# Float32 coefficients as direct weights of the inverse column transform in a convolution plus Haar-wavelet kernel

## The diff under test

The rounded and the remainder copies of the inverse column transform are gone. inv_cols takes the float32 coefficients as weights out of the store itself, with one element in every 64 taken, and each of the two coefficient blocks multiplies a 128-column table of its own and writes its own 128 output columns. Since the coarse coefficients concern both halves, the two blocks' row on partition 0 is combined first into sum and difference: in place by VectorE for the rows of the coarse items (couple_sides), and for all other rows by way of a small tile `edge`, to which partition 0's rows are brought by DMA, combined on VectorE (combine_edge), and returned by DMA, four times per image. The store's axes are reordered, the spectrum copy is split in two (its first half reversed), and the inverse units come one step earlier in the list.

```diff
@@ -65,13 +65,24 @@
         end = last_forward_step(b)
         for j in range(2 * UNITS):
             fwd_at[end - 63 + j] = b * 2 * UNITS + j
-            inv_at[end + 8 + j] = b * 2 * UNITS + j
+            inv_at[end + 7 + j] = b * 2 * UNITS + j
         for j in range(ITEMS - 1):
             item_at[end - 27 + j] = b * 2 * ITEMS + j
             item_at[end + 6 + j] = b * 2 * ITEMS + ITEMS + 1 + j
         for j in range(2):
             item_at[end + 4 + j] = b * 2 * ITEMS + ITEMS - 1 + j
     return fwd_at, inv_at, item_at
+
+
+def edge_schedule():
+
+    load_at, turn_at = {}, {}
+    for b in range(BATCH):
+        end = last_forward_step(b)
+        for n, last_item in enumerate((end - 12, end + 3, end + 21, end + 36)):
+            load_at[last_item + 2] = (b, n)
+            turn_at[last_item + 2 if n % 2 else last_item + 3] = (b, n)
+    return load_at, turn_at
 def conv_wavelet_kernel(nc, x, net_tab, bias,
@@ -91,10 +104,10 @@
         def sem(name):
             return ctx.enter_context(nc.semaphore(name))
-        coef = sb("coef", [P, 2, NBLK, 2 * ITEMS, CH, 2])
+        coef = sb("coef", [P, 2, NBLK, 2 * ITEMS, 2, CH])
         rows_fwd = sb("rows_fwd", [P, P])
         fwd = sb("fwd", [P, NBLK, SIDE])
-        inv = sb("inv", [P, NBLK, SIDE], f32r)
+        inv_half = sb("inv_half", [P, NBLK, P])
         inv_blk = sb("inv_blk", [P, P], f32r)
         mix = sb("mix", [P, PAR * CH])
         v_sb = sb("v_sb", [P, 2 * ITEMS, 16])
@@ -108,10 +121,11 @@
         spec = sb("spec", [P, 2, 2, SIDE])
         mixed = sb("mixed", [P, 3, 1024])
         signs = sb("signs", [P, 3, 1024], bf16)
-        turned = sb("turned", [P, 2, 2, 2, NBLK, P], f32r)
         cols = sb("cols", [P, 2, 2, 2, SIDE], f32r)
         done = sb("done", [P, RING, 2, SIDE])
         pair_sum = sb("pair_sum", [P, NBLK, CH])
+        edge = sb("edge", [2 * ITEMS, 4, 2 * CH])
+        edge_sum = sb("edge_sum", [1, 2, 4 * CH])
         norm_sb = mixed[:, 0, :].rearrange("p (a b) -> p a b", b=16)
         arg = mixed[:, 1, 0:256]
@@ -216,6 +231,27 @@
                 _, _, cp = unit_place(u)
                 after(sp, conv_psum, u - 1)
                 sp.dma_start(toep_y[:, u % 2, :, :], toeplitz_of(1, cp, 0)).then_inc(y_loaded[u % 2], 16)
+
+            def edge_rows(n, block):
+
+                h, part = divmod(n, 2)
+                a = 2 + part * 2 * (ITEMS // 2)
+                e = 2 * ITEMS if part else a + 2 * (ITEMS // 2)
+                return coef[0:1, h, block, a:e, :, :].rearrange("p g a c -> p g (a c)"), e - a
+
+            def load_edge(b, n):
+                h, part = divmod(n, 2)
+                sp.wait_ge(thresholded, b * 2 * ITEMS + (h * (ITEMS + 1) + (ITEMS // 2, ITEMS - 1)[part]))
+                after(sp, edge_back, 32 * (4 * b + n))
+                for block in range(NBLK):
+                    src, rows_n = edge_rows(n, block)
+                    sp.dma_start(edge[0:rows_n, block, :], src).then_inc(edge_loaded, 16)
+
+            def return_edge(b, n):
+                sp.wait_ge(edge_ready, 4 * b + n + 1)
+                for block in range(NBLK):
+                    dst, rows_n = edge_rows(n, block)
+                    sp.dma_start(dst, edge[0:rows_n, 2 + block, :]).then_inc(edge_back, 16)
             def keep_conv(u):
                 sp.wait_ge(conv_ready, u + 1)
@@ -248,6 +284,10 @@
                     store(inv_at[step - 2])
                 if step + 4 in inv_at:
                     load_resid(inv_at[step + 4])
+                if step in edge_load_at:
+                    load_edge(*edge_load_at[step])
+                if step in edge_back_at:
+                    return_edge(*edge_back_at[step])
             for s in range(RING):
                 sp.wait_ge(stored[s], 16 * len(range(s, N_UNITS, RING)))
@@ -314,9 +354,9 @@
                 after(pe, spec_ready, users(spec_bank, k))
                 for g in range(2):
                     o = g * SIDE
-                    four = [coef[:, h, m, 2 * q:2 * q + 2, :, g].rearrange("p g c -> p (g c)") for m in range(NBLK)]
-                    mm(ps[:, spec_bank(k), o:o + EDGE], four[0], fwd[:, 0, 0:EDGE], start=True, stop=False, skip_group_check=True)
-                    last = mm(ps[:, spec_bank(k), o + SIDE - EDGE:o + SIDE], four[1], fwd[:, 1, SIDE - EDGE:SIDE],
+                    two_rows = [coef[:, h, m, 2 * q + g, :, :].rearrange("p a c -> p (a c)") for m in range(NBLK)]
+                    mm(ps[:, spec_bank(k), o:o + EDGE], two_rows[0], fwd[:, 0, 0:EDGE], start=True, stop=False, skip_group_check=True)
+                    last = mm(ps[:, spec_bank(k), o + SIDE - EDGE:o + SIDE], two_rows[1], fwd[:, 1, SIDE - EDGE:SIDE],
                               start=False, stop=True, skip_group_check=True)
                 last.then_inc(spec_psum, 1)
@@ -333,13 +373,17 @@
                 last.then_inc(mix_psum, 1)
             def inv_cols(v):
-                pe.wait_ge(turned_ready, v + 1)
+                b, h, cp = unit_place(v)
+                if h == 0:
+                    pe.wait_ge(split_ready, b + 1)
+                else:
+                    pe.wait_ge(thresholded, (b + 1) * 2 * ITEMS)
+                pe.wait_ge(edge_back, 32 * (4 * b + 2 * h + 2))
                 after(pe, cols_ready, users(cols_bank, v))
                 for c in range(2):
-                    for part in range(2):
-                        for m in range(NBLK):
-                            last = mm(ps[:, cols_bank(v), c * SIDE:(c + 1) * SIDE], turned[:, v % 2, part, c, m, :], inv[:, m, :],
-                                      start=(part, m) == (0, 0), stop=(part, m) == (1, NBLK - 1))
+                    for m in range(NBLK):
+                        last = mm(ps[:, cols_bank(v), (c * NBLK + m) * P:(c * NBLK + m + 1) * P],
+                                  coef[:, h, m, :, :, 2 * cp + c].rearrange("p g a -> p (g a)"), inv_half[:, m, :], start=True, stop=True)
                 last.then_inc(cols_psum, 1)
             def inv_rows(v):
@@ -380,14 +424,16 @@
             def take_coef(u):
                 _, h, cp = unit_place(u)
                 act.wait_ge(coef_psum, u + 1)
-                after(act, turned_ready, u + 1 - 2 * UNITS)
-                nc.scalar.copy(coef[:, h, :, :, 2 * cp:2 * cp + 2, :].rearrange("p b g c r -> p c (b g) r"),
-                               ps[:, B_COEF, :].rearrange("p (c n r) -> p c n r", c=2, r=2)).then_inc(coef_ready, 1)
+                after(act, cols_psum, u + 1 - 2 * UNITS)
+                nc.scalar.copy(coef[:, h, :, :, :, 2 * cp:2 * cp + 2].rearrange("p b g a c -> p (b g a) c"),
+                               ps[:, B_COEF, :].rearrange("p (c n) -> p n c", c=2)).then_inc(coef_ready, 1)
             def take_spec(k):
                 act.wait_ge(spec_psum, k + 1)
                 after(act, mix_psum, k - 1)
-                nc.scalar.copy(spec[:, k % 2, :, :].rearrange("p r q -> p (r q)"), ps[:, spec_bank(k), :]).then_inc(spec_ready, 1)
+                src = ps[:, spec_bank(k), :].rearrange("p (r q) -> p r q", r=2)
+                nc.scalar.copy(spec[:, k % 2, :, 0:P], src[:, :, P - 1::-1])
+                nc.scalar.copy(spec[:, k % 2, :, P:SIDE], src[:, :, P:SIDE]).then_inc(spec_ready, 1)
             def sign_and_size(k):
                 act.wait_ge(scaled, k + 1)
@@ -395,16 +441,6 @@
                 nc.scalar.activation(signs[:, k % 3, :], mixed[:, k % 3, :], ACT.Sign)
                 nc.scalar.activation(mixed[:, k % 3, :], mixed[:, k % 3, :], ACT.Abs).then_inc(size_ready, 1)
-            def turn_high(v):
-                b, h, cp = unit_place(v)
-                if h == 0:
-                    act.wait_ge(split_ready, b + 1)
-                else:
-                    act.wait_ge(thresholded, (b + 1) * 2 * ITEMS)
-                after(act, cols_psum, v - 1)
-                nc.scalar.copy(turned[:, v % 2, 0, :, :, :].rearrange("p c b (g r) -> p c (b g) r", r=2),
-                               coef[:, h, :, :, 2 * cp:2 * cp + 2, :].rearrange("p b g c r -> p c (b g) r")).then_inc(turned_high, 1)
-
             def cols_to_high(v):
                 act.wait_ge(cols_psum, v + 1)
                 after(act, done_psum, v - 1)
@@ -415,8 +451,6 @@
                     cols_to_high(inv_at[step - 1])
                 if step - 2 in fwd_at:
                     take_coef(fwd_at[step - 2])
-                if step + 1 in inv_at:
-                    turn_high(inv_at[step + 1])
                 if step in item_at:
                     sign_and_size(item_at[step])
                 if step + 2 in item_at:
@@ -502,10 +535,28 @@
                 dve.wait_ge(steps, 2 * b + 2)
                 V.tensor_copy(coarse[0], pair_sum[:, :, :]).then_inc(ready, 1)
+            def combine_edge(b, n):
+                rows_n = 2 * (ITEMS // 2 - n % 2)
+                dve.wait_ge(edge_loaded, 32 * (4 * b + n + 1))
+                V.tensor_tensor(edge[0:rows_n, 2, :], edge[0:rows_n, 0, :], edge[0:rows_n, 1, :], ALU.add)
```

(65 more changed lines are left out.)

## The computation

```python
# layer 0, per channel (all in float32)
k = einsum('ijk,imk->ijmk', hx, hy)            # outer product of two 256-tap filters
y = irfft2(rfft2(x) * rfft2(k) / n)[:256, :256]   # causal convolution by k
x = y + x * bias
# layer 1
f1 = haar2d(x)
for i in range(2):
    f4 = einsum('bchw,oc->bohw', f1 * v[i], conv_w[i])
    acc += sign(f4) * relu(abs(f4) - tau[i])
out = haar2d(acc, inverse=True) + x
```

## Baseline

| | before |
|---|---|
| median of three runs | 2019.08 us |
| profiled execution, its own time | 2017.82 us |
| its span | 2016.0 us |
| TensorE matmul busy | 1887.8 us (94%) |
| TensorE weight loads busy | 1748.7 us (87%) |
| VectorE busy | 1234.1 us (61%) |
| ScalarE busy | 1203.6 us (60%) |
| GpSimd busy | 1211.9 us (60%) |
| mean granted TensorE clock | 0.986 of full speed |
| DMA queue, share of 16 engines' span | 68.7% |

### One profiled run, no edit

How to read it: one execution, slowest core, us unless ns; L and a number is a source line. 1 busy time by engine, 2 the same in 40 slices (tenths; PEclk the granted TensorE clock), 3 DMA queues, 4 the chain that set the end, 5 groups by cost and what they waited for, 6 DMA issues and landing times.

```text
span 2016.0 us, 41770 instructions
## 1 busy us (share of the span) xinstructions
PE 1887.8 (94%) x15888; PEld 1748.7 (87%) x15888; DVE 1234.1 (61%) x1586; ACT 1203.6 (60%) x1796; POOL 1211.9 (60%) x772
## 2 busy tenths in 40 slices
PE   5889999899999999999999999999999999977677
PEld 4779999899999999899999999899999999866655
DVE  2223555766655556866665655776674565688875
ACT  1233555666656566676755656666665665666754
POOL 0001555767655665876664566776673656699985
PEclk9999999899999999999999999999999999989989
DMA  5887776476787887466688878466678888423257
GB/s 171 236 248 223 215 211 198 124 213 218 216 288 237 247 239 238 152 214 209 221 262 259 243 241 241 152 212 213 219 237 274 248 234 249 154 74 105 95 174 234
DMA packets 288514, 425.18 MB, mean 211 GB/s; under 512 B 24896, under 2 KB 156352, under 8 KB 288320
## 3 DMA queue, kind: packets, MB, share of 16 engines
q1 hardware_dynamic: 288320, 422.51, 68.7%
HBM read 287.93 MB, written 134.48 MB: 210 GB/s over the span
## 4 chain that ended last, share of the span: by engine, by line
PE 79%; POOL 10%; DMA 7%; DVE 2%; ACT 1%; issue 1%; SPq 0%; ACTq 0%; DVEq 0%
PE ps L331 11%; PE ps L284 11%; PE ps L293 10%; PE ps L304 10%; PE ps L341 9%; PE ps L318 7%; PE ps L283 6%; PE ps L295 5%; PE ps L319 5%; DMA img<-in_x 4%; PE ps L349 4%; POOL mixed L531 4%; POOL turned L544 3%; DMA out<-done 2%; POOL coef L538 2%; DVE conv L466 1%
## 5 line engine op out<-in xcount | busy, mean ns | idle before, releaser
L531 POOL TENSOR_TENSOR mixed<-mixed,t_sb 128x1024 f32<-128x1024 f32 x256 | 496.5, 1939 | 353.8 <-ACT mixed L396 353.7
L544 POOL TENSOR_TENSOR turned<-coef,turned 128x512 fp32r<-128x512 f32 x256 | 400.3, 1564 | 437.3 <-ACT turned L405 437.3
L466 DVE SCALAR_TENSOR_TENSOR conv<-img,bias_sb,ps 128x256 f32<-128x256 f32 x512 | 223.3, 478 | 321.0 <-PE ps L295 320.8
L411 ACT CAST cols<-ps 128x512 fp32r<-128x512 f32 x256 | 149.8, 585 | 420.4 <-PE ps L341 419.8
L481 DVE SCALAR_TENSOR_TENSOR mixed<-mixed,signs 128x1024 f32<-128x1024 f32 x256 | 367.9, 1437 | 33.8 <-POOL mixed L531 33.5
L284 PE MATMUL ps<-toep_x,img 128*128 128x128 f32 x2048 | 339.0, 278 | 24.1 <-DMA img<-in_x 16.4
L331 PE MATMUL ps<-mix,spec 64*128 64x128 f32 x4096 | 300.7, 286 | 55.1 <-DVE mixed L474 52.0
L331 PEld LDWEIGHTS ps<-mix,spec 64*128 64x128 f32 x4096 | 252.4, 189 | 90.2 <-issue 52.2
L538 POOL TENSOR_TENSOR coef<-mixed 128x512 f32<-128x512 f32 x256 | 328.7, 1284 | 1.3 <-DVE mixed L481 1.3
L493 DVE TENSOR_TENSOR done<-ps,done 128x512 f32<-128x512 f32 x256 | 176.1, 688 | 247.5 <-PE ps L349 240.6
L341 PE MATMUL ps<-inv,turned 128*128 128x256 f32 x2048 | 308.4, 293 | 14.1 <-POOL turned L544 13.8
(11 more groups left out here) (34 smaller groups left out, 2209.9 us busy)
## 6 DMA issues: line engine op xcount, KB each, us to landing
toep_y<-taps_dram SPq DMA_DIRECT2D x256, 256.0 KB, 4.6
conv_dram<-conv SPq DMA_DIRECT2D x256, 256.0 KB, 5.0
img<-in_x SPq DMA_DIRECT2D x128, 512.0 KB, 5.6
done<-conv_dram SPq DMA_DIRECT2D x256, 256.0 KB, 4.7
out<-done SPq DMA_DIRECT2D x256, 256.0 KB, 4.6
img<-in_x SPq DMA_DIRECT2D x128, 256.0 KB, 4.1
toep_x<-taps_dram SPq DMA_DIRECT2D x128, 256.0 KB, 3.9
toep_x<-taps_dram SPq DMA_DIRECT2D x128, 128.0 KB, 3.3
```

The lines of the kernel that those rows point to most:

```text
L531: G.tensor_tensor(v, v, t_sb[:, h * ITEMS + q, :].unsqueeze(2).to_broadcast([P, 16, CH]), ALU.subtract).then_inc(diff_ready, 1)
L544: G.tensor_tensor(turned[:, v % 2, 1, :, :, :].rearrange("p c b (g r) -> p c (b g) r", r=2), coef[:, h, :, :, 2 * cp:2 * cp + 2, :].rearra ...
```

## Forecast, written ahead of the run

TensorE was taken to bound most of the kernel, and GpSimd the last image while items run. The terms 12 - 15 + 25 + 5 gave 27 us less, so 1992 us, range 1965 to 2018 us.

## On the chip

The edit cost 7.9% of the run time.

The change made the kernel slower: 2179.4 us median (2176.37 to 2180.89, 4 runs) against 2020.46 us, a ratio of 1.0788 with a 95% interval of 1.0763 to 1.0812. That is 159 us more, where 27 us less was forecast. From here on "before" is the kernel before and "after" is the changed kernel. Later sections compare with 2019.98 us, the median of all 13 runs of before.

What follows compares the result with a forecast made beforehand.

Steps and rivals of the forecast that it cites:

- four float32 products of 128 columns, the form of haar_rows, which takes 0.89 us: Where TensorE is the limit: new inv_cols priced at 0.89 us against 0.95 us, about 12 us less over 192 units.
- edge trips: Twice per image VectorE waits on a DMA, and inv_cols at the second half: 3 to 5 us per image, about 15 us.
- The rival: inv_cols weights at a stride of 64 load slower: 0.2 us per unit, about 50 us, near 2040 us; slower outcomes 0.10.
- both waits: VectorE for a DMA just issued, 4 to 5 us a transfer; inv_cols for the way back at the second half's start.
- The new form of inv_cols: Where TensorE is the limit: 0.06 us less in each of 192 units, about 12 us.
- the steps with items: Last image, while items still run: 0.8 us off each of 31 steps, 25 us less.
- the earlier start: Last image: the inverse starts earlier, 2 us less.
- the steps behind them: Last 32 steps, TensorE busy 17.71 of 20 us, stores on the chain: 3 us less.
- The mechanism given for the steps with items: Last image: GpSimd, busy 50.00 of 50 us, loses turn_low's 2.25 us a step; VectorE is next at some 4.5 us.

## Looking back

### Why the prediction was wrong

The main cause of the measured 159 us is the stride at which the new inverse column transform (inv_cols) reads its weights. The coefficient store keeps the 64 channels innermost, so the 128 weights of a channel lie 64 float32 values apart. Eight instructions of inv_cols took 1.75 us in the changed kernel, 0.95 us in the one before, and 0.89 us when the changed kernel took its weights from 128 neighbouring values of a table and was otherwise left alone. That one edit brought the kernel from 2179.4 to 2016.9 us. In a series of bare products ahead of the kernel's work, with no other engine busy, 24 products took 5.36 us with weights of the store at a stride of 1 and 10.55 us at 64.

**The step that failed: "four float32 products of 128 columns, the form of haar_rows, which takes 0.89 us".** The prediction priced inv_cols at the price of a neighbour, the forward row transform, with the same type, shape and count, and took 12 us off. The neighbour's weights are contiguous, and those of inv_cols are not; the same products cost twice as much, 1.75 us. Beside the forward work of 192 units TensorE is nearly always the limit, so 0.86 us a unit came through whole: where the edge trips were left out, the stage with forward work ended at 1904.8 us with strided weights and at 1741.3 us with contiguous ones, 163.5 us apart. A row may be taken as a price only if the access pattern also matches.

**The rival was named and mis-sized.** As the way to a slower kernel the prediction gave just this stride, with 0.2 us a unit, about 50 us, and an end near 2040 us, and it gave all outcomes slower by over 0.5% a chance of 0.10. Measured was 0.80 us a unit over the kernel before (1.75 against 0.95 us), and nothing in the old profile gave the 0.2 us. The prediction itself noted that weight loads were busy 225.13 of 240 us in the middle, which left little room to hide loads that grew from 193 to 310 ns. The only weights with a stride in the old kernel were those of the items' column transform (haar_cols), at 2, and its instructions took 0.23 to 0.24 us for two, where the changed kernel, which reads them contiguously, takes 0.22 us. The bare products show the same small cost, 5.66 against 5.36 us at a stride of 2, but 11.20 us at 4. A stride of 2 told nothing of a stride of 64.

The Trainium skill bears on this, under "SBUF — State Buffer", section "Door 1: The DMA port swizzle", and in "Advanced Engine Details and Errata", section "SBUF Cachelines": SBUF has lines of 16 bytes, and at least two hits on a line are needed for full speed. The trace agrees: two float32 values share a line at a stride of 2 (0.24 us a product), none at 4 and above (0.44 us and more, no worse at 64); at 3, where of four values two share a line, a product took 0.35 us. The first of these pages also puts the stride that is free at 4 float32 values; here 4 already paid in full, with 11.20 us for 24 products against 5.36, and the measurement decides.

**The edge trips were mis-sized.** The edge trips are the DMAs that bring partition 0's rows out to a small tile and back, four times per image. The prediction put 3 to 5 us per image and 15 us in all for them. Taking them out gave 39 us with strided weights (2179.4 to 2140.0) and 45 us with contiguous ones (2016.9 to 1972.1), 10 to 11 us per image. The prediction had named both waits, VectorE's for the way out and inv_cols' for the way back; the sizes failed. The way from the convolution's eviction to the returned rows was about 12.8 us, as the first DMA is issued after four others on the same queue, and TensorE, with one step of about 8 us to fill it, waited three times, 20.0 us in all and up to 6.8 us at a time. VectorE waited 44.9 us (10 times), and without the trips TensorE also waited 10 us less for VectorE's results ahead of the channel mixing.

**The gain without stride and trips came near its forecast, in part by luck.** The new form of inv_cols was to give 12 us where TensorE is the limit, and the last image, without the copies, 30 us: 25 us from the steps with items, 2 us from the earlier start, 3 us from the steps behind them. With contiguous weights and no edge trips the kernel took 1972.1 us. The stage with forward units ended 12.8 us earlier than before, but 0.06 us a unit from inv_cols is only about half of what a step gained (7.64 to 7.53 us). The rest is haar_cols, whose stride of 2 the new order of the store removed and which the prediction left out, and 7.6 us more of idle time on TensorE took part of it back. In the last image the steps with items took 34.5 us less (186.3 to 151.8 us), against 27 us forecast, and the steps behind them nothing (75.6 and 76.1 us), against 3 us.

The mechanism given for the steps with items held: GpSimd, busy 50.00 of 50 us before, left the limit to VectorE, and a step went from 5.31 to 4.08 us, 1.23 us less where 0.8 us was forecast. The prediction had left open how much VectorE's thresholding would shrink: it took 2291 ns an instruction in the last image before, 1827 ns there without stride and edge trips, and 1272 ns in the changed kernel, where GpSimd is busy 37.26 of 50 us. The Trainium skill, "SBUF — State Buffer", section "Who interferes with whom", says that a VectorE instruction with two SBUF inputs contends with a GpSimd instruction that reads SBUF; the thresholding has two such inputs, and the trace agrees, with 2291 ns beside a GpSimd that never rests and 1272 ns beside one that does.

The sum as measured: 48 us gained (2020.0 to 1972.1, 42 forecast), 45 us lost to the edge trips (15 forecast), 162 us lost to the stride (none forecast): 159 us slower. Either loss alone was enough to undo the gain or nearly so: with the edge trips and contiguous weights the kernel was 3 us faster than before, with strided weights and no edge trips 120 us slower.

### What to carry to other kernels

Before an operand is read "for free" out of a tile that another stage laid out, look at its innermost stride: float32 weights or moving columns at a stride of 4 elements or more took twice the time of contiguous ones here, and the old copies on ScalarE and GpSimd, which had a third of their time to spare in the middle, were the cheaper way (2020 against 2179 us). Take a row of the profile as the price of a new instruction only if type, shape and stride all match. A DMA round trip cost its place in the queue, both transfers and the issue times here, 12.8 us in all; such a trip has to be started that much ahead of its user.

### What was not expected of the hardware

- The penalty for strided float32 weights of TensorE is flat from a stride of 4 on: 24 float32 products took 11.20 us at a stride of 4, 11.41 at 8, 10.48 at 16 and 10.55 at 64, against 5.36 us contiguous; a stride of 3 took 8.32 us, and one of 2 took 5.66 us.
- The moving side pays as the weights do: 10.88, 11.20 and 10.56 us at strides of 4, 8 and 64 with contiguous weights.
- A cost of 0.86 us per unit on TensorE came through whole for 192 units (163.5 us) and almost not at all in the last image (5.7 us), where VectorE had set the pace at 4.08 us a step and the strided products made it 4.29 us.
